# A decoder layer stack on eight cores: context keys and values projected beside the last state-space norm, output projections by pairs of tiles, and the start of the scan rearranged

**Profile.** The page is one execution under the profiler, slowest core; times in us unless marked ns, Lnnn a source line. Parts: engine busy times, 40 slices in busy tenths (PEclk is TensorE's granted clock), DMA queues, the critical chain, the costliest instruction groups (busy, mean ns, idle before and its releaser), DMA issues. The chain is left out here.

```text
span 1988.3 us, 19202 instructions; the slowest of 8 cores (1974.4 to 1988.3 us)
## 1 busy us (share of the span) xinstructions
PE 1518.6 (76%) x6136; PEld 807.9 (41%) x6136; DVE 1362.7 (69%) x1979; ACT 896.3 (45%) x1532; POOL 1095.8 (55%) x618
## 2 busy tenths in 40 slices
PE   6287777768686878744598576888799999689768
PEld 2022222222232322211343232333588888336657
DVE  0399999999998999999445555660664644655442
ACT  5377686857685777734423223454111111113320
POOL 0599999999999999999200120111264644300000
PEclk9688777768787887765798586897699999799889
DMA  3747564654656474542200164300210100272000
GB/s 68 163 85 168 110 143 91 156 124 105 142 108 155 86 169 95 136 86 60 44 0 0 43 127 43 38 7 1 85 64 33 64 32 1 102 167 68 25 0 6
DMA packets 104102, 159.27 MB, mean 80 GB/s; under 512 B 39745, under 2 KB 60946, under 8 KB 103618
## 3 DMA queue, kind: packets, MB, share of 16 engines
q1 hardware_dynamic: 104002, 158.04, 35.2%
HBM read 133.11 MB, written 23.72 MB: 79 GB/s over the span
## 5 line engine op out<-in xcount | busy, mean ns | idle before, releaser
L618 POOL TENSOR_TENSOR arena<-arena 128x1024 f32<-128x1024 f32 x256 | 597.0, 2356 | 22.2 <-DMA arena<-mb_dt_rows 22.2
L765 ACT ACTIVATE psum<-arena 128x512 f32<-128x512 f32 x512 | 339.1, 684 | 158.4 <-DVE arena L839 129.9
L861 DVE TENSOR_TENSOR_SCAN psum<-psum,arena 128x512 f32<-128x512 f32 x320 | 391.3, 1242 | 23.9 <-ACT psum L765 10.7
L958 PE MATMUL psum<-arena 128*32 128x512 f32 x1024 | 186.6, 817 | 170.4 <-POOL arena L598 142.0
L861 DVE TENSOR_TENSOR_SCAN arena<-psum,arena 128x512 f32<-128x512 f32 x192 | 238.3, 1241 | 84.2 <-POOL arena L618 67.7
L598 POOL TENSOR_TENSOR arena<-arena 128x1024 f32<-128x1024 f32 x96 | 225.7, 2351 | 11.9 <-DVE arena L861 4.5
L286 POOL TENSOR_TENSOR rounded<-arena,rounded 128x512 fp32r<-128x512 f32 (+1 forms) x72 | 151.2, 2111 | 138.4 <-DVE rounded L281 138.4
L839 DVE TENSOR_TENSOR arena<-psum,arena 128x512 f32<-128x512 f32 x320 | 213.8, 668 | 0.0
L898 PE MATMUL psum<-arena 128*128 128x512 f32 x256 | 152.4, 741 | 46.1 <-ACT arena L704 34.9
L291 PE MATMUL psum<-rounded 128*128 128x512 f32 (+1 forms) x512 | 174.2, 340 | 9.0 <-DVE rounded L286 5.8
L292 PE MATMUL psum<-rounded 128*128 128x512 f32 (+1 forms) x512 | 173.8, 339 | 0.0
(11 more groups left out here) (324 smaller groups left out, 2457.2 us busy)
## 6 DMA issues: line engine op xcount, KB each, us to landing
arena<-mb_dt_rows SPq DMA_DIRECT2D x128, 512.0 KB, 8.5
arena<-L_ffn_w SPq DMA_DIRECT2D x34, 512.0 KB, 5.6
arena<-mb_bc_rows SPq DMA_DIRECT2D x32, 512.0 KB, 10.6
mb_dt_rows<-arena SPq DMA_DIRECT2D x32, 512.0 KB, 9.1
arena<-f_parts SPq DMA_DIRECT2D x48, 128.0 KB, 7.3
arena<-L_attn_in_proj_w SPq DMA_DIRECT2D x4, 1024.0 KB, 13.6
f_parts<-arena SPq DMA_DIRECT2D x12, 256.0 KB, 5.9
arena<-l_k_parts SPq DMA_DIRECT2D x24, 128.0 KB, 4.9
```

The lines of the kernel that those rows point to most:

```text
L618: eng.tensor_tensor(drive[:, v % RD], dt_units[:, i % 2, j:j + 2, 1, :], bc_units[:, g % 2, 0, q:q + 1, :].to_broadcast([P, 2, BANK]), ALU ...
L765: eng.activation(state(u), dt_units[:, i % 2, j, 0, :], ACT.Exp, scale=a_neg[:, g // BLOCK % 2, p:p + 1]).then_inc(decay_ready, 1)
L861: eng.tensor_tensor_scan(hidden(u), state(u), drive[:, u // 2 % RD, u % 2, :], first, ALU.mult, ALU.add).then_inc(scanned, 1)
L958: mm = eng.matmul(ps[32 * k:32 * k + 32, Y + m % 2, :], sums, hc[:, (u - j + k) % RW, :], start=False, stop=q == NP - 1)
```

**Starting point.**

| | before |
|---|---|
| time, median of 3 | 2011.76 us (2002.89 to 2099.66) |
| the profiled execution | 1990.06 us, span 1988.3 us on the slowest core |
| TensorE busy | 1518.6 us (76%) |
| VectorE busy | 1362.7 us (69%) |
| GpSimd busy | 1095.8 us (55%) |
| ScalarE busy | 896.3 us (45%) |
| granted TensorE clock, by core | 0.825 to 0.838 |

**Task.**

```python
# state-space block, 4 times: x = x + mamba(layer_norm(x)), then a layer norm with weights
xz = h @ in_w;  u, z = split(xz)
u  = silu(cb + sum(pad(u)[:, k:k+L] * cw[:, k] for k in range(4)))
dbl = u @ xw
dt = softplus(dbl[..., :64] @ dtw + dtb);  Bm, Cm = dbl[..., 64:80], dbl[..., 80:]
h_t = exp(dt * A) * h_(t-1) + dt * u * Bm;  y = h . Cm + u * Dp
return (y * silu(z)) @ ow
...
# query-softmax attention on the context: Q = x, K1 = K2 = ctx, 16 heads
Qp = Q @ Wq + bq;  K1p = K1 @ Wk1 + bk1;  K2p = K2 @ Wk2 + bk2
V1p = K1p @ Wv1 + bv1;  V2p = K2p @ Wv2 + bv2
A = softmax(Q_ @ K_.T / sqrt(256), axis=1)          # over the queries
out = layernorm(merge(Q_ + A @ V_), g0, beta0)
out = layernorm(out + relu(out @ Wo + bo), g1, beta1)
...
# causal self-attention, then the experts
x = x + attention(layernorm(x)) @ wo + bo
```

**Modification.** First segment. The input projection has a semaphore of its own and its weights are loaded ahead of the norm weights and of the second half of `x`; the convolution is computed by VectorE (one multiply and three multiply-adds of 128 x 512 for each of four chunks) in place of 16 diagonal matmul pairs, whose diagonals are now written between later units; the activation tables are loaded in another order; the broadcast loads of the first unit's rows and steps are cut into pieces, and the pieces are ordered by the unit that needs them.

Between state-space block and query attention. Keys and values are projected while the last norm runs, values for the 77 context rows once, and spread to the 616 head-and-key rows by a 0/1 matrix; the mask that keeps a head's own columns moves into the scaling of the values. The query transposes wait for the norm tile by tile.

Output projections of query attention and of self-attention go by pairs of tiles: transpose, copy and project a pair while the next is on its way. The first norm's scale and shift go into the copy on ScalarE (and to GpSimd for the residual); the self-attention's bias is added to `x` on GpSimd ahead of time.

```diff
+    sh.early_at = sh.top
...
-        for t in range(0, NT, TS):
+        def load_x(t):
             eng.dma_start(sh.x[:, t:t + TS, :], ins["x"].rearrange("b (t p) d -> p (b t) d", p=P)[:, t:t + TS, :])\
                 .then_inc(x_loaded[t // TS], 16)
-        for dst, name in ((n_w, "norm_w"), (n_b, "norm_b")):
-            eng.dma_start(dst, ins["L0_attn_" + name].rearrange("i (c p) -> p i c", p=P),
-                          allow_slow_non_contiguous=True).then_inc(n_loaded, 16)
+
+        def load_norms():
+            for dst, name in ((n_w, "norm_w"), (n_b, "norm_b")):
+                eng.dma_start(dst, ins["L0_attn_" + name].rearrange("i (c p) -> p i c", p=P),
+                              allow_slow_non_contiguous=True).then_inc(n_loaded, 16)
 
         def load(i):
+            eng.dma_start(w_in, ins["L0_attn_in_proj_w"][i].rearrange("(c p) n -> p c n", p=P)).then_inc(w_in_loaded, 16)
+            if i == 0:
+                load_norms()
             for dst, src in (
-                (w_in, ins["L0_attn_in_proj_w"][i].rearrange("(c p) n -> p c n", p=P)),
+                (cw, ins["L0_attn_conv_w"][i].rearrange("(m p) k -> p m k", p=P)),
+                (cb, ins["L0_attn_conv_b"][i].rearrange("(m p) -> p m", p=P)),
+            ):
+                eng.dma_start(dst, src, allow_slow_non_contiguous=True).then_inc(taps_loaded, 16)
+            for dst, src in (
                 (w_x, ins["L0_attn_xproj_w"][i].rearrange("(m p) n -> p m n", p=P)),
                 (w_dt[0:R, :], ins["L0_attn_dtproj_w"][i]),
-                (cw, ins["L0_attn_conv_w"][i].rearrange("(m p) k -> p m k", p=P)),
-                (cb, ins["L0_attn_conv_b"][i].rearrange("(m p) -> p m", p=P)),
                 (dtb, ins["L0_attn_dtproj_b"][i].rearrange("(m p) -> p m", p=P)),
+                (a_log, ins["L0_attn_A_log"][i]),
...
+        def load_first_rows(q):
+
+            rows = bc_rows[0].rearrange("(k q n) s -> n k q s", k=2, n=NP)
+            for n in range(NP):
+                eng.dma_start(bc_units[32 * n:32 * n + 32, 0, :, q], rows[n:n + 1, :, q].broadcast_to([32, 2, BANK]))\
+                    .then_inc(first_rows[q], 16)
+
+        def load_first_steps(half):
+
+            rows = dt_rows[0].rearrange("(j s) k t -> s j k t", j=NP)
+            for n in range(NP):
+                eng.dma_start(dt_units[32 * n:32 * n + 32, 0, 2 * half:2 * half + 2], rows[:, 2 * half:2 * half + 2])\
+                    .then_inc(first_steps[half], 16)
+
+        load_x(0)
         load(0)
+        load_x(TS)
         load_out(0)
         store_rows(0)
-        load_rows(0)
-        for i in range(M):
-            store_steps(i)
-            if i < 1:
-                load_steps(i)
+        eng.wait_ge(bc_stored, 16)
+        load_first_rows(0)
+        store_steps(0)
+        eng.wait_ge(dt_stored[0], 16)
+        for half in range(2):
+            load_first_steps(half)
+        for q in range(1, NP):
+            load_first_rows(q)
+            store_steps(q)
...
-            if u % PER_M == 0:
-                eng.wait_ge(dt_in[i % 2], i // 2 * 64 + 64)
-            if p == 0:
-                eng.wait_ge(bc_in[g % 2], g // 2 * 64 + 64)
+            if u % PER_M == 0 and i:
+                eng.wait_ge(*steps_in(i))
+            if p == 0 and g:
+                eng.wait_ge(*rows_in(g))
+            if v < 2:
+                eng.wait_ge(first_steps[v], 64)
+            if u < PER_M and u % NP == 0:
+                eng.wait_ge(first_rows[q], 64)
...
         def silu_u(f, half):
             for m in (2 * half, 2 * half + 1):
                 k = use(f, CV + m)
+                if f == 0:
+                    eng.wait_ge(convolved, (m + 1) * KC)
+                    eng.activation(uc[:, 0, m, :], uc[:, 0, m, :], ACT.Silu, bias=cb[:, m:m + 1]).then_inc(taken[k % NF], 1)
+                    continue
...
-        eng.wait_ge(n_loaded, 32)
         exp_tables()
         eng.wait_ge(*sh.constants)
         eng.wait_ge(eps_ready, 1)
         deviation(0)
         for t in range(TS):
             normalize(0, t)
+        eng.wait_ge(n_loaded, 32)
         for c in range(DC):
             rows(0, c)
         eng.wait_ge(zeros_ready, 1)
         eng.activation(u_in[:, :, 0:PAD], zeros, ACT.Copy).then_inc(head_ready, 1)
+        copy_u(0, 0)
+        copy_u(0, 1)
+        eng.preload_act_table_set("silu_and_others")
+        for m in (2, 3):
+            copy_u(0, m)
+        silu_u(0, 0)
+        silu_u(0, 1)
+        eng.preload_act_table_set("softplus")
+        rows_of_x(0)
+        next_head(0)
         for m in range(M):
-            tap_diagonals(0, m)
-            copy_u(0, m)
+            k = use(0, DTP + m)
+            eng.wait_ge(front_done, k + 1)
+            eng.activation(dt[:, m, 0, :], bank(k), ACT.Softplus, bias=dtb[:, m:m + 1]).then_inc(taken[k % NF], 1)
+        exp_tables()
         decays_of(0)
-        silu_u(0, 0)
         skip_diagonals(0)
-        silu_u(0, 1)
-        exp_tables()
-        next_head(0)
-        rows_of_x(0)
-        for half in range(2):
-            steps(0, half)
         eng.wait_ge(a_ready, 1)
         for u in range(SEGS * UNITS):
             g, m, q, j = of_unit(u)
             p, i = u % UNITS, u // PER_M
-            if u % PER_M == 0:
-                eng.wait_ge(dt_in[i % 2], i // 2 * 64 + 64)
+            if u % PER_M == 0 and i:
+                eng.wait_ge(*steps_in(i))
+            if u in (0, 2):
+                eng.wait_ge(first_steps[u // 2], 64)
...
+            elif u in (6, 8, 10, 12):
+                tap_diagonals(0, u // 2 - 3)
...
+        def convolve_here(m):
+
+            eng.wait_ge(taps_loaded, 32)
+            wait_taken(eng, use(0, UP + m))
+            if m == 0:
+                eng.wait_ge(head_ready, 1)
+            eng.tensor_scalar(uc[:, 0, m, :], u_in[:, m, 0:BANK], cw[:, m, 0:1], None, ALU.mult).then_inc(convolved, 1)
+            for tap in range(1, KC):
+                eng.wait_ge(convolved, m * KC + tap)
+                eng.scalar_tensor_tensor(uc[:, 0, m, :], u_in[:, m, tap:tap + BANK], cw[:, m, tap:tap + 1], uc[:, 0, m, :],
+                                         ALU.mult, ALU.add).then_inc(convolved, 1)
+
+        for m in range(M):
+            convolve_here(m)
...
-            eng.wait_ge(w_loaded, (f // BLOCK + 1) * (16 * NW))
+            eng.wait_ge(w_in_loaded, (f // BLOCK + 1) * 16)
...
-        for m in range(M):
-            convolve(0, m)
...
+class ContextKeys:
+
+
+    def __init__(self, sh):
+        self.sh, self.free = sh, sh.free
+        assert sh.top <= sh.early_at
+        sh.top = sh.early_at
+        take = sh.take
+        self.w = {n: take("p (c n) -> p c n", DC * D, c=DC) for n in ("Wk1", "Wk2", "Wv1", "Wv2")}
+        self.cols = {n: take(None, DC) for n in ("bk1", "bk2")}
+        self.raw = take(None, D)
+        self.s = {k: sh.sem("ck_" + k) for k in ("loaded", "late_in", "turned", "rows", "k_done", "k_moved", "v_done", "v_moved",
+                                                 "spread", "filled", "heads", "own", "k_ready")}
+        self.H8 = P // DH
+        self.KEYS = self.H8 * CK
+        self.KT = -(-self.KEYS // P)
+        self.PAIRS = self.KT
...
+    def load(self, eng):
+        ins, s = self.sh.ins, self.s
+        for n, dst in self.w.items():
+            eng.dma_start(dst, ins["L0_xattn_" + n].rearrange("(c p) n -> p c n", p=P)).then_inc(s["loaded"], 16)
+        for n, dst in self.cols.items():
+            eng.dma_start(dst, feature_columns(ins["L0_xattn_" + n]), allow_slow_non_contiguous=True).then_inc(s["loaded"], 16)
+        eng.dma_start(self.raw[0:CK], ins["ctx_1024"].rearrange("b k d -> k (b d)")).then_inc(s["loaded"], 16)
+        eng.wait_ge(*self.free)
...
+        for n in range(4):
+            j, m = n // 2, n % 2
+            eng.wait_ge(s["k_moved"], n + 1)
+            eng.tensor_tensor(self.kh[:, j, m], self.kT[:, j, m].unsqueeze(1).to_broadcast([P, H8, CK]),
+                              self.of_head.unsqueeze(2).to_broadcast([P, H8, CK]), ALU.mult).then_inc(s["k_ready"], 1)
...
+    def project(self, eng):
+        s, ps, w = self.s, self.sh.psum, self.w
+        eng.wait_ge(*self.free)
+        eng.wait_ge(s["loaded"], 16 * 7)
+        for c in range(DC):
+            mm = eng.transpose(ps[:, 7, c * CK:(c + 1) * CK], self.raw[0:CK, c * P:(c + 1) * P], self.sh.ident[0:CK, 0:CK])
+        mm.then_inc(s["turned"], 1)
+        eng.wait_ge(s["rows"], 1)
+        for n in range(4):
+            j, m = n // 2, n % 2
+            for k in range(DC):
+                mm = eng.matmul(ps[:, 6, n * CK:(n + 1) * CK], w[("Wk1", "Wk2")[j]][:, k, m * P:(m + 1) * P], self.rows[:, k, :],
+                                start=k == 0, stop=k == DC - 1)
+            mm.then_inc(s["k_done"], 1)
+        eng.wait_ge(s["late_in"], 32)
+        eng.wait_ge(s["k_moved"], 4)
+        for j in range(2):
+            dst = ps[0:CK, 7, j * D:(j + 1) * D]
+            for k in range(DC):
```

(207 more changed lines are left out.)

155 lines of the change are left out of this document (84 added, 71 removed).

**After the run.** New time over old: 0.9633, so faster.

The kernel after takes 1932.13 us (median of 4 runs, 1928.41 to 1941.59). Against the kernel before the ratio is 0.9633, with a 95% interval of 0.9563 to 0.9702: faster by 3.7%, some 74 us on 2007.3 us. So the size of the gain lies between 65 and 74 us, by the runs it is measured against.

The account below looks back on a forecast made before the run. The prediction took four serial stretches, in which the large engines mostly wait, as what the change shortens, with scan and attention units keeping their pace. Gains 22 + 14 + 7 + 8 = 51 us gave 1960 us, range 1930 to 1988.

Parts of the forecast that it names:

- The start: Start of the state-space block: first drive term about 27 us earlier, 5 us given back to late broadcasts, net 22 us.
- some 12 us sooner: Within the start: convolution on VectorE overlaps the projections, ends near 28 us, so step sizes are stored some 12 us sooner.
- Keys and values beside the norm: Last query move to first scores: 17.2 us of values vanish, last norm held up 6 to 8 us, net 14 us.
- The query attention's output projection: VectorE waits 20.8 us for this projection; pairs of tiles hide the transposes, gaining 7 us.
- The self-attention's output projection: VectorE waits 26.8 us for this projection; pairs hide the transposes and bias matmuls go, gaining 8 us.
- The way to the other side: New loads and ScalarE moves add waits as large as removed, TensorE's clock stays low in projections; time near 2015 us.

**Why the prediction was right, but for one term of its sum.**

The main cause of the outcome: the change shortens four serial stretches, in which the large engines wait for one another, and what is taken out of them reaches the end of the program, since the long stages between them keep their pace. In the means of the eight cores the start of the scan, net of what the first segment gives back, gains 25.4 us, the stretch from the end of the scan to the first scores 16.5 us, the query attention's output projection 14.1 us and the self-attention's 9.2 us. That is 65.2 us; the experts begin 63.4 us earlier (1397.3 to 1334.0 us), and the ratio is 0.9633 (0.9563 to 0.9702). Each part put alone into the kernel before gave its own ratio: the start 0.9869, keys and values 0.9933, the pairs of tiles 0.9862; their product is 0.9668.

The measured 1932.13 us lies in the forecast range of 1930 to 1988 us, near its low end, 28 us under the forecast 1960 us. About half of that is the sum, 51 us forecast for 65.2 us; the other half lies in the starting point of 2011.76 us, as the later runs of the kernel before that count in the ratios of the single parts have a median of 1997.58 us.

- *The start, forecast 22 us: 25.4 us.* The forecast put the first drive term 27 us earlier, at 48 us; it moved from 77.7 to 49.0 us. On the pages of the slowest cores its steps came near: the input projection at 14.29 us where 12 us were forecast (it waited for ScalarE's copy, no longer for a load), the convolution's end at 29.7 us for 28 us, the steps' store at 37.23 in place of 50.09 us for "some 12 us sooner". With the pieces of the first broadcasts taken back the first drive term stood at 61.3 us and with the convolution back on TensorE at 56.1 us, so these are worth 12.0 and 6.8 us; the other 9.6 us no run took apart. One reading was wrong: the forecast had the first step loads queue behind the full row loads. In the trace before, the row loads were issued from 46.36 us and the last had landed by 61.2 us, before the step loads were issued at 62.35 us. What lay behind the row loads was the store of the steps, issued at 50.09 us, for whose landing the step loads wait; beside the step loads went three more stores, issued from 64.11 us. After the change the step loads are issued 6.35 us after this store in place of 12.26 us, and the first drive term follows them by 7.7 us in place of 13.2 us. Of the 28.7 us only 3.3 us were given back in the first segment, where 5 us were forecast. The forecast had worked that out from 2 MB in 13 us, about 154 GB/s, for the later broadcasts. With the stores beside them the transfers moved more than that, before the change too (30 to 110 us, in slices of 2 us, GB/s, first before and then after):

```profile
GB/s 0 0 0 0 0 0 0 33 60 103 146 209 212 202 234 144 74 213 199 215 197 227 404 375 231 199 225 197 131 2 0 0 0 0 8 0 0 78 223 201
```

```profile
GB/s 0 0 33 170 152 164 39 86 240 225 217 217 211 289 300 336 265 356 199 215 219 197 107 0 0 6 238 207 211 203 193 4 0 0 0 0 0 0 31 227
```

- *Keys and values beside the norm, forecast 14 us: 16.5 us.* Both sides of the account came as forecast. The 17.2 us of values between the last query move and the first scores are down to 0.74 us, and the norm takes 6.2 us longer, within the forecast 6 to 8 us. Alone, the part brought the stretch from 52.6 to 35.6 us.

- *The query attention's output projection, forecast 7 us: 14.1 us. This is the term that was mis-sized.* It counted the hidden transposes and left the projection itself at its pace, 3.15 us a tile. That was the pace at a granted clock of 0.50 (1.2 GHz); the stretch took 54.0 us on all eight cores, and on each of them the clock stayed at 0.50 to the end of the projection with TensorE busy all the time. The forecast spoke of a low clock only as a danger, not as something that the change could end. In the kernel after the clock returns to 2.4 GHz within the projection, on six of eight cores early (stretches of 38.2 to 38.6 us), on two late (44.5 us; 0.50 for three slices of 5 us, then 0.84). With the old serial order and nothing changed but the bias, added by 128 rows in place of one, the stretch already fell from 54.0 to 43.4 us in the mean, on every core. Of these 10.7 us about 3 us are the form of the bias, as a tile took 1.69 us with the one-row bias and 1.30 us with 128 rows at the same clock of 1.00; the rest goes with the clock. By itself the pairs' order would be worth less than it brought: on the two cores whose clock rose late the whole gain is 9.5 us. Which element of the pairs' list lets the clock rise there, where one-row bias matmuls remain, stays open; the same list rose early on six cores and late on two.

- *The self-attention's output projection, forecast 8 us: 9.2 us.* That the size came out is in part luck. The slowest core, whose page the forecast read, was one of two that ran this projection at half the clock and took 31.3 us from the last scaled head output to the experts, where the other six took 18.9 us. After the change all eight take 11.9 to 14.4 us, so 9.2 us is a mean of gains near 6 us from 18.9 us and near 19 us from 31.3 us. The forecast named two causes, hidden transposes and the loss of the bias matmuls. At full clock a tile took 1.69 us with its bias matmuls before and takes 0.87 us without them after (core 4 of both); over eight tiles that is 6.6 us (an estimate), nearly all of the 6.9 us from 18.9 to 11.9 us, and little is left for the transposes.

- *The way to the other side, new waits as large as those removed and a low clock in the projections, with a time near 2015 us:* the waits came, 2.49 us for the second half of the first steps and 6.2 us in the norm, and were small beside the gains; the clock did not stay low.

What the clock did can be told from two kernels. In the kernel before it went to 0.58 and 0.50 while TensorE waited for the norm (busy 2.78 of 8 us), and stayed at 0.50 through two slices in which TensorE was busy 8.00 of 8.00 us. With the bias on 128 rows it fell alike, and was at 1.00 in the first slice that was busy 8.00 of 8.00 us. The Trainium skill, in "TensorE: Matmul & The Clock Gate", section "What's actually happening", says that the throttled clock is the default state and that activity releases it, by how busy the engine has been. The fall fits that; the return does not follow from the busy time that the profile shows alone, and the measurement decides.

**What to carry to other kernels.**

Read a stretch's granted clock beside its durations before pricing a change in it: a serial stretch that runs at 1.2 GHz can have a second gain in it, which counting hidden instructions does not find. Look at biases added by a matmul of one row: here they cost 0.39 us a tile more than on 128 rows at the same clock, and with them the query projection stayed at half the clock. Where stages stand one behind the other, work that needs none of a stage's results (keys and values of the context) can go into the stage before; its cost there is what the engines that carry both lists wait for one another, here 6.2 us. Cut the first loads to what the first unit needs. Check each part by its own stretch on every core: the query projection before took 54.0 to 54.1 us on all cores, where whole times scattered by several microseconds; and check the stretches behind it too, as one of them, with nothing changed in it, came in a fast and a slow form.

**What the runs showed of the hardware that was not expected.**

- A projection of the same number of matmuls and columns took 3.15 us a tile with a one-row bias matmul pair in it and 1.30 us with the bias on 128 rows; the clock was 0.50 in the first and 1.00 in the second (core 4). The whole stretch was 54.0 us and 43.0 to 43.9 us, with all 8 cores agreeing in both. At a clock of 1.00 a tile with the one-row bias took 1.69 us.
- The self-attention's serial projection came in two forms, 18.9 and 31.3 us, by core and execution: the slow one on 2 of 8 cores in the kernel before, on 5 with the keys and values moved alone, on 4 with the start alone, and on none with the bias on 128 rows or with the pairs. With the bias on 128 rows the clock fell to 0.50 on 5 of 8 cores as well, but was back at 1.00 within the projection.
- Two cores lost about 17 us in unchanged last stages of one execution of the kernel after, at a lower granted clock than the other six in several slices.
